# Head of x against both pieces of the coupler in one product of 64 columns, the two results added on VectorE

### Which function is being tuned?

```python
v = _gn(x)                                              # groups of 2 channels
logits = conv1x1(v, coupler_w) + coupler_b              # 8 sets a pixel
sel = softmax(logits, axis=1); sel = sel / sel.sum(axis=1)
conv = conv3x3(v, w, pad=1).reshape(b, 8, 64, h, w) + bias   # 8 sets x 64 channels
out = x + einsum('bschw,bshw->bchw', conv, sel)
```

### Which lines change?

Before, each tile of logits takes six products of 32 columns into one PSUM region: for each of the two points, the head of x with the head of the coupler, the head of x with its tail, and the tail of x with its head. After, the head of x meets head and tail of the coupler in one product of 64 columns, which go to two regions (c = 0 and c = 1); the tail of x meets the coupler's head in a product of 32 columns, added to region c = 1. The logits no longer fit beside each other in one bank: tiles 0 to 5 go to `side`, tiles 6 to 8 to `w_bank`. VectorE scales region c = 1 and adds the bias, waits for that, then scales region c = 0 and adds it, by bank and image: eight operations in place of one in a later round, and in round 0 two in place of one for the first part and six in place of one for the second. The bias is held twice (16 columns), `cw_pts` is laid out by image, and its tails are made in three operations in place of two.

```diff
-        cw_pts = sb("cw_pts", [P, 2, 3, 2 * SETS], F16)
+        cw_pts = sb("cw_pts", [P, 2, 2, 3, SETS], F16)
...
-        logit_ps = side[:, 0:PIX * SETS]
-        group_ps = side[:, PIX * SETS:PIX * SETS + 3]
-        bound_ps = side[:, PIX * SETS + 4:PIX * SETS + 6]
+        logit_ps = [bank[:, 0:8 * SETS * tiles].rearrange("p (t c b k) -> p t c b k", c=2, b=2, t=tiles)
+                    for bank, tiles in ((side, SOON), (w_bank, TPI - SOON))]
+        group_ps = side[:, 8 * SETS * SOON:8 * SETS * SOON + 3]
+        bound_ps = side[:, 8 * SETS * SOON + 4:8 * SETS * SOON + 6]
...
+        small_added = sem("small_added")
...
-                lg = logit_ps.rearrange("p (b t a s) -> p t a b s", b=2, t=TPI, a=2)
                 for t in range(TPI):
                     at = slice(PW + t * P, PW + (t + 1) * P)
-                    parts = [(v, k, c) for k in range(2) for v, c in ((v_head, 0), (v_head, 1), (v_tail, 0))]
-                    for n, (v, k, c) in enumerate(parts):
-                        last = nc.tensor.matmul(lg[:, t, :, :, :], v[:, k, at], cw_pts[:, c, 1 - k:3 - k, :],
-                                                start=n == 0, stop=n == len(parts) - 1)
+                    lg = logit_ps[t // SOON][:, t % SOON, :, :, :]
+                    for k in range(2):
+                        nc.tensor.matmul(lg, v_head[:, k, at],
+                                         cw_pts[:, :, :, 1 - k:3 - k, :].rearrange("p c b a s -> p c b (a s)"),
+                                         start=k == 0, stop=k == 1, skip_group_check=True)
+                    for k in range(2):
+                        last = nc.tensor.matmul(lg[:, 1, :, :], v_tail[:, k, at],
+                                                cw_pts[:, 0, :, 1 - k:3 - k, :].rearrange("p b a s -> p b (a s)"),
+                                                start=False, stop=k == 1, skip_group_check=True)
                 last.then_inc(logit_done, 1)
...
                 dve.wait_ge(logit_done, m + 1)
-                dve.scalar_tensor_tensor(logit[:, px, :], logit_ps.rearrange("p (q s) -> p q s", s=SETS)[:, px, :], undo[:, 1:2],
-                                         cb_all.unsqueeze(1).to_broadcast([P, px.stop - px.start, SETS]),
-                                         ALU.mult, ALU.add).then_inc(signal, 1)
+                pieces = ((0, 0), (0, 1), (1, 0), (1, 1))
+                pieces = pieces if part is None else pieces[:1] if part == 0 else pieces[1:]
+                for c in (1, 0):
+                    if c == 0:
+                        dve.wait_ge(small_added, m + 2 if part is None else part + 1)
+                    for which, b in pieces:
+                        lo = (b * TPI + which * SOON) * 2
+                        tiles = TPI - SOON if which else SOON
+                        dst = logit[:, lo:lo + 2 * tiles, :].rearrange("p (t a) s -> p t (a s)", a=2)
+                        added = cb_all.unsqueeze(1).to_broadcast([P, tiles, 2 * SETS]) if c else dst
+                        last = dve.scalar_tensor_tensor(dst, logit_ps[which][:, :, c, b, :], undo[:, 1:2], added, ALU.mult, ALU.add)
+                    last.then_inc(small_added if c else signal, 1)
```

More of the change, by code:

```diff
@@ L118, in program @@
         lanes_of = [consts[:, 4 * P + 2 * SETS + k:4 * P + 2 * SETS + k + 1] for k in range(2)]
-        late_consts = sb("late_consts", [P, P + SETS + C + 1])
+        late_consts = sb("late_consts", [P, P + 2 * SETS + C + 1])
         eye_mat = late_consts[:, 0:P]
-        cb_all = late_consts[:, P:P + SETS]
-        bias_all = late_consts[:, P + SETS:P + SETS + C]
-        sign = late_consts[:, P + SETS + C:P + SETS + C + 1]
+        cb_all = late_consts[:, P:P + 2 * SETS]
+        bias_all = late_consts[:, P + 2 * SETS:P + 2 * SETS + C]
+        sign = late_consts[:, P + 2 * SETS + C:P + 2 * SETS + C + 1]
         turn_half = [sb(f"turn_half{k}", [P, P]) for k in range(2)]
@@ L758, in coupler_heads @@
             def coupler_heads():
-                act.activation(cw_pts[:, 0, 1:3, :], cw_pair.unsqueeze(1).to_broadcast([P, 2, 2 * SETS]), ACT.Copy,
+                cw = cw_pair.rearrange("p (b s) -> p b s", s=SETS)
+                act.activation(cw_pts[:, 0, :, 1:3, :], cw.unsqueeze(2).to_broadcast([P, 2, 2, SETS]), ACT.Copy,
                                scale=half_scale[:, 1:2]).then_inc(c_heads, 1)
-                act.activation(cw_pts[:, 0, 0, :], cw_pair, ACT.Copy, scale=minus_half_scale[:, 1:2]).then_inc(c_heads, 1)
+                act.activation(cw_pts[:, 0, :, 0, :], cw, ACT.Copy, scale=minus_half_scale[:, 1:2]).then_inc(c_heads, 1)
             def bound_of(r):
@@ L1051, in coupler_tails @@
             def coupler_tails():
-                cw_two = cw_pair.unsqueeze(1).to_broadcast([P, 2, 2 * SETS])
+                cw = cw_pair.rearrange("p (b s) -> p b s", s=SETS)
                 dve.wait_ge(c_heads, 2)
[L1055 to L1058, removed]
+                for at, by in ((0, minus_half_scale), (1, half_scale), (2, half_scale)):
+                    last = dve.scalar_tensor_tensor(cw_pts[:, 1, :, at, :], cw, by[:, 1:2], cw_pts[:, 0, :, at, :],
+                                                    ALU.mult, ALU.subtract)
+                last.then_inc(c_tails, 1)
             def first_input_point(part):
@@ L1297 @@
     constants = np.concatenate([matrices.reshape(P, 4 * P), coupler, side > 0, side < 0], axis=1).astype(np.float32)
-    late_constants = np.concatenate([eye, np.broadcast_to(np.asarray(L0_conv_coupler_b), (P, SETS)),
+    late_constants = np.concatenate([eye, np.broadcast_to(np.tile(np.asarray(L0_conv_coupler_b), 2), (P, 2 * SETS)),
                                      np.broadcast_to(np.asarray(L0_conv_bias), (P, C)), side], axis=1)
```

### Where does the old version spend its time?

One profiled execution on the slowest core, in us unless ns is written; L12 is line 12 of the kernel. 1 busy time (PEld: TensorE's weight loads), 2 busy tenths in 40 slices (PEclk: granted clock), 3 DMA queues, 4 the chain that ended last, 5 costly groups with the idle time before them and its releaser, 6 DMA issues.

```text
span 313.6 us, 7817 instructions
## 1 busy us (share of the span) xinstructions
PE 306.7 (98%) x2898; PEld 146.4 (47%) x2898; DVE 265.0 (84%) x466; ACT 114.0 (36%) x215; POOL 228.5 (73%) x328
## 2 busy tenths in 40 slices
PE   8998999999999999999999999999999999999995
PEld 7634444455444444444544444444544444444443
DVE  4796999698799987888799988888799988888886
ACT  1693473466021164557121164365221111111112
POOL 5502978999995899999943999899944799444443
PEclk9999999999999999999999999999999999999999
DMA  7365260035510830044610640025210470010002
GB/s 246 130 191 148 77 180 1 2 88 155 183 39 2 229 81 2 2 107 124 200 33 0 182 125 0 0 64 155 50 39 0 112 201 0 2 54 24 0 2 76
DMA packets 26094, 25.92 MB, mean 83 GB/s; under 512 B 1617, under 2 KB 21201, under 8 KB 25681
## 3 DMA queue, kind: packets, MB, share of 16 engines
q1 hardware_dynamic: 25632, 22.01, 26.0%
q10 hardware_dynamic: 432, 3.54, 3.3%
HBM read 10.99 MB, written 4.72 MB: 50 GB/s over the span
## 4 chain that ended last, share of the span: by engine, by line
PE 79%; DVE 5%; POOL 2%; issue 2%; ACT 1%; DVEq 0%; POOLq 0%; ACTq 0%
PE pair L413 77%; PE side L400 1%; DVE half L946 1%; DVE pair L910 1%; DVE pair L912 1%; DVE pair L926 1%; DVE high L927 1%; POOL v_pts L1173 1%; PE w_bank L553 0%; POOL quarter L1202 0%; ACT m_sb L708 0%; POOL x_res L1195 0%; POOL mixed L1206 0%; ACT high L691 0%; ACT pair L691 0%
## 5 line engine op out<-in xcount | busy, mean ns | idle before, releaser
L413 PE MATMUL pair<-w_head,op 64*128 64x512 f16 x1716 | 209.2, 376 | 1.7 <-DVE half L946 1.3
L413 PEld LDWEIGHTS pair<-w_head,op 64*128 64x128 f16 x1716 | 83.0, 94 | 103.1 <-DVE half L946 3.4
L413 PE MATMUL pair<-w_tail,op 64*128 64x512 f16 x858 | 115.9, 376 | 0.0
L708 ACT ACTIVATE m_sb<-pair 128x512 f32<-128x512 f32 x71 | 42.3, 596 | 167.6 <-PE pair L413 167.3
L1202 POOL TENSOR_TENSOR quarter<-half 128x256 f32<-128x256 f32 x71 | 52.1, 734 | 48.3 <-DVE half L946 48.3
L413 PEld LDWEIGHTS pair<-w_tail,op 64*128 64x128 f16 x858 | 42.1, 94 | 50.5
L910 DVE TENSOR_TENSOR pair<-pair,m_sb 128x512 f32<-128x512 f32 x71 | 49.3, 695 | 19.1 <-ACT m_sb L708 19.1
L946 DVE TENSOR_TENSOR half<-pair,high 128x512 f32<-128x512 f32 x71 | 49.1, 692 | 10.1 <-ACT high L691 0.9
L926 DVE TENSOR_TENSOR pair<-pair,sel_now 128x512 f32<-128x512 f32 x69 | 48.1, 697 | 7.4 <-PE pair L413 6.0
L912 DVE TENSOR_TENSOR pair<-m_sb,pair 128x512 f32<-128x512 f32 x71 | 48.6, 685 | 0.0
L927 DVE TENSOR_TENSOR high<-pair,sel_now 128x512 f32<-128x512 f32 x69 | 46.9, 680 | 0.0
(11 more groups left out here) (128 smaller groups left out, 161.4 us busy)
## 6 DMA issues: line engine op xcount, KB each, us to landing
x_res<-x_pix SPq DMA_DIRECT2D x8, 576.0 KB, 5.9
op<-v_head SPq DMA_DIRECT2D x28, 150.0 KB, 4.9
op<-v_tail SPq DMA_DIRECT2D x28, 150.0 KB, 3.9
out<-y_out SPq DMA_DIRECT2D x7, 576.0 KB, 3.8
x_raw<-x ACTq DMA_DIRECT2D x3, 1152.0 KB, 6.1
x_raw<-x SPq DMA_DIRECT2D x3, 384.0 KB, 3.9
w_raw<-weight SPq DMA_DIRECT2D x3, 384.0 KB, 7.0
op<-v_head SPq DMA_DIRECT2D x8, 75.0 KB, 2.8
```

Of the source, the lines that this page charges most:

```text
L413: last = nc.tensor.matmul(dst, op[b][lanes, part, j, at:at + P], w[lanes, j, r, :], start=fresh and term == 0 and r == 0, stop=term == 2 a ...
L708: act.activation(m1_sb[:, i % LOOK, :], pair[i % SETS_OF_BANKS][:, 0, :], ACT.Copy) \
```

### How fast was the old version?

| | before |
|---|---|
| time, median of 3 runs | 315.82 us (315.69 to 316.06) |
| span of the profiled execution | 313.6 us |
| mean granted TensorE clock | 0.999 of full speed (2.4 GHz) |
| TensorE busy | 306.7 us (98%) |
| VectorE busy | 265.0 us (84%), 466 instructions |
| GpSimd busy | 228.5 us (73%) |
| ScalarE busy | 114.0 us (36%) |
| logit products | 216 of 32 columns, 176 ns median |
| `with_bias`, 36 pixel columns (three rounds) | 0.51 us |
| TensorE's waits for `halve` | 1.3 us in all, one wait |

### What did the forecast say?

The prediction took TensorE, busy for 98% of the span, to bound the kernel, with its saving kept only if VectorE keeps up. Three rounds' 2.3 us plus 0.3 us at the start made 2.6 us slower: 318.4 us, range 316.4 to 320.2.

### Faster or slower?

New time over old: 1.0121, so slower.

| | before | after |
|---|---|---|
| time, median of 6 runs each | 315.94 us (315.32 to 316.52) | 319.49 us (318.77 to 320.75) |
| ratio after to before | | 1.0121 (95% interval 1.0104 to 1.0137) |
| span of the profiled execution | 313.6 us | 317.4 us |
| TensorE, VectorE busy | 306.7, 265.0 us | 307.2, 269.3 us |
| a later logit stage, first product to the next stage's first | 1.45 us | 1.07 us |

What follows compares the result with a forecast made beforehand.

Steps and rivals of the forecast that it cites:

- TensorE's saving: Logit stage: 18 x 30 + 18 x 27 ns = 1.03 us, 0.42 us less a stage, 1.7 us over four stages.
- VectorE's price: Later rounds: one operation of 0.51 us becomes eight, taking 1.9 us, 1.4 us more.
- The slack: Round's end: 0.2 us between the halve ending at 244.25 us and the products needing its bank at 244.45 us.
- the wait for the halve that was named: TensorE's products at 244.45 us would wait for the halve ending at 244.25 us once 0.2 us of slack is used.
- the start: Round 0: six operations for one, about 1.0 us more against 0.64 us of slack, so 0.3 us slower.
- the first transition: One of three rounds in which TensorE ends 1.4 - 0.42 - 0.2 = 0.8 us later, 2.3 us together.
- The wait at the start: 0.64 us between the halve ending at 46.39 us and the products at 47.03 us, set against about 1.0 us more.

### Why the prediction of a slower kernel was right, and what its size missed

**Main cause.** VectorE's added work, not the products, makes the kernel slower. With the four products a tile and a single operation of VectorE in each place (it leaves out the sum of the two regions and the second bank) the kernel took 314.16 us beside 315.47 us for the kernel before (1.4 us faster); with the six products of before and VectorE's added operations alone it took 321.16 us (5.7 us slower). In a later round the work lies where VectorE has no pause left: with the same eight operations put one step earlier, into VectorE's wait for tile 13, the kernel took 315.75 us in place of 319.5 us.

**TensorE's saving, right.** The prediction put a product of 64 columns at 30 ns and the stage at 0.42 us less; the stage measured 1.07 us in place of 1.45 us, 0.38 us less. From start to start a product of 64 columns takes 29 ns and one of 32 columns 25 to 26 ns, so the wider product costs little more. The Trainium skill, page "TensorE: Matmul & The Clock Gate", section "Wait — 56ns, not 53.3ns?", states a floor of about 25 ns from start to start however few the columns; the trace's 25 ns agrees.

**VectorE's price, nearly right.** The prediction estimated 1.9 us for the eight operations, 1.4 us more than before. Their first start to the next operation's start is 1.84 us against 0.54 us, 1.30 us more: short operations that each carry most of their cost whatever their size (two of 48 elements take 0.43 us, where one of 288 took 0.51 us).

**The slack, right in size and partly by luck.** The prediction took 0.2 us of slack, read at a halve at the end of the third round, and so 0.8 us later per transition (from one round's logit products to the next round's). The second and third transition cost 0.74 and 0.75 us, which leaves 1.30 - 0.38 - 0.75 = 0.17 us of slack; with the six products of before they cost 1.13 us each, again 1.30 - 1.13 = 0.17 us. But the wait for the halve that was named did not come: its products started right behind the ones before them. TensorE waits mainly for the seeds of tile 17 and of the next round's first tile, in the first transition for that of tile 15 too (its waits for a tile's second seed went from 0.2 to 3.0 us in all). That the slack read at one wait fitted another is luck.

**The terms that were mis-sized: the start and the first transition.** The forecast gave 0.3 us for the two and six operations at the start and 0.8 us for the first transition, 2.6 us in all; measured were 3.8 us. With the eight operations in the later rounds alone (the start has one operation in each place, and the sum is left out there) the kernel was 1.9 us slower, with 0.7 us for each transition and about 0.4 us gained at the start. So the start's operations bring 1.9 us more on top, 3.8 - 1.9, where the forecast had 0.7 us (its 0.3 us net and the 0.4 us gained). In the one profile of the change these 1.9 us are 0.26 + 0.38 = 0.64 us at the start, 1.58 - 0.71 = 0.87 us in the first transition, and 0.38 us of lateness that stands ahead of all changed instructions.

The step that failed is that the operations behind were taken to keep their times. VectorE's operations whose two inputs both lie in SBUF do not when GpSimd works beside them. At the start, the subtraction of the maximum took 1.00 to 1.01 us in all three profiles with single operations there: it began 0.04 us behind a GpSimd operation of 0.83 us. With the two and six operations it began beside the next GpSimd operation, an addition of 1.00 us. In two profiles, 0.010 and 0.012 us behind that one's start, it took 0.35 us, and the start cost 0.26 us net. In two others, 0.024 and 0.028 us behind, it took 1.18 and 1.19 us, and the start cost 1.2 and, with the six products of before, 1.6 us. So the 0.26 us that comes near the forecast's 0.3 us is luck: the subtraction happened to fall from 1.01 to 0.35 us. In the first transition of the profile after, a product of 36 elements took 0.69 us in place of 0.20 us, and a halve began 0.36 us later behind its multiplication than it usually does: together 0.85 us, about what this transition cost beyond the others.

The wait at the start was misread as well. The prediction read 0.64 us of slack between a halve and the products at 47.03 us, in a profile that already held one such long subtraction (its 1.0 - 0.64 us is 0.36 us, which it put down as 0.3). After the change those products do not wait for the halve; VectorE's lateness reaches TensorE at a seed at 62.24 us, 0.64 us later than before, 0.38 us of it brought along from ahead of the logits.

The rows fit the Trainium skill, page "SBUF — State Buffer", section "Who interferes with whom": a VectorE instruction with two SBUF inputs contends with a GpSimd instruction that reads SBUF, the port pair that they share is locked by one of them, and the order of issue decides which one waits. The trace agrees that one of the two keeps its time while the other is held: with the work moved one step earlier, GpSimd's addition kept its time and ran from 38.54 to 39.53 us, and VectorE's subtraction from 38.56 to 39.74 us. In all five profiles with a subtraction of 1.0 us or more at the start, it ended 0.21 to 0.22 us after GpSimd's operation. The order of issue is not shown, as GpSimd's start is the earlier one in all the profiles, also where it was the one held. No run took GpSimd's operation away, so that it holds VectorE's is read from these rows and not shown by an experiment.

**Open.** How the 1.9 us divides between the start and the first transition differs from run to run: the same instructions at the start cost 0.26 us in one profile and 1.2 us in another. Why a halve waits 0.49 us early in the first transition, and not 0.13 us, was not found; with the added operations at the start alone it waits as long.

### What carries over to other kernels?

Time saved on the busiest engine is a gain only if its neighbour's added work fits in its slack, and that slack is read at the tightest wait in the whole stretch without a pause, here a round's end, 20 us behind the change. Where a neighbour must do more, put the work into a wait that it already has: the same eight operations cost some 3 us behind tile 13's multiplications and next to nothing ahead of them. Splitting one operation of 288 elements into eight costs 1.30 us, and the fewer columns on TensorE gave 0.38 us for it.

### What was not expected of the hardware?

A subtraction on VectorE with both inputs in SBUF took 1.18 and 1.19 us in place of 0.35 us in two profiles, where an addition on GpSimd had begun 0.024 and 0.028 us earlier. In two others GpSimd's had begun 0.010 and 0.012 us earlier; there VectorE's kept its 0.35 us, and GpSimd's took 1.22 and 1.23 us in place of 1.00 us. So in these four profiles a shift of some 0.015 us between two engines goes with some 0.8 us on one of them. The kernel with the added operations at the start alone ranged from 314.58 to 316.67 us, against 315.00 to 315.86 us for the kernel before beside it. Only its fastest execution was profiled: that such meetings make this spread fits, but is not shown.
